# Values once per token pair, a staggered padded attention, and loads moved into the first stage

## The chip, the cores and the metric

The kernel runs on one core of one Trainium2 chip. The metric is the time of one execution on the device in microseconds, as a median of several runs. Runs of this kernel lie between 5242.09 and 5247.76 us.

## What is computed

The reference is a decoder of four layers over 128 sequences of 64 tokens, 128 features each, in fp32. Each layer has a self attention, a cross attention to a second input `ctx` of the same shape, and a feed-forward part; after each of these twelve parts comes `x = layernorm(x + part(x))`. The parts that the change touches:

- **four attentions with 16 heads of 8 features**: layer 0's self attention (causal) and cross attention, layer 1's cross attention (masked rows) and layer 3's self attention (a relative bias). Each is `softmax(q k^T / sqrt(8) + bias) v` per head, where `v = src @ Wv`, and an output projection (except in the last).
- **layer 2's cross attention**, the padded one, with a single head of 128 features:

```python
scores = einsum('bqd,bkd->bqk', x, ctx) / sqrt(128)
mask   = (idx[None, :, None] >= p) & (idx[None, None, :] >= p)   # p: the length of each sequence
attn   = softmax(where(mask, -1e13, scores), axis=2)
out    = einsum('bqk,bkd->bqd', attn, ctx) @ W + b
```

The other seven parts (a quantised feed-forward part, a linear attention, two layers of routed experts, an RWKV stack, a joint attention and slot experts) are not touched.

## The kernel before, in words

x and ctx lie in SBUF for the whole kernel, features on the 128 partitions, all 8192 tokens along the free axis (`k["x"]`, `k["ctx"]`, 4 MB each). `program` (L3219) first loads thirteen constants, `cols` (the bias vectors), and x and ctx in four pieces each, all from the SyncE queue, waits for everything, and then calls one function per part. Each part opens a block of its own, with a barrier behind it (L42), and begins by loading its weights (L252 to L256 in `mha`).

**`mha` (L176)** works on 32 tiles of 256 tokens (four sequences). Every engine has its own list of steps per tile. `staggered(turns, period, *steps)` (L145) writes all steps of all tiles of one engine in the order of `tile * period + place`; the places are the tables `PLACES` (L152), one per stage. The numbers set only the order in which an engine issues its steps; what starts when is set by semaphores. Engines issue strictly in that order, so a step that waits holds all behind it on its engine. Per tile:

- PE: `project` (keys L290, queries L291), `values` (L299), `scores` in two halves (L314), `transposes` in two halves (L327), `outputs` (row sums L342 and weighted values L349), `project_out` (L357, L359 in two of the stages), `variance` (L364). An fp32 product shows as two passes on PE, a transpose as one.
- ACT: `copy_k` (L406), `copy_queries` (L377), `spread_v` (L418), exponentials (L425), copies of the transposed halves (L391), reciprocals and norms (L243 to L247, L439, L441).
- DVE: `add_bias` (L486), `row_max` (L507), `subtract` (L517), `normalise` (L526), `residual` (L532), `close` (L538 or L540), a copy of a transposed half where there is no bias (L393). `subtract` reads its scores from SBUF (the tile E) in the two stages with a bias and from PSUM in the other two; its second operand, the row maxima, lies in SBUF in all four.
- POOL: `spread_k` (L268) multiplies the keys with a 0/1 pattern into `Kbd`, one block per head.

`values` computes each sequence's values twice, into both halves of the partitions of PSUM, because `Vz`, the tile that `outputs` reads, holds a head's columns in either half and zeros elsewhere; `spread_v` on ACT copies the right columns from PSUM into it, in four instructions of 64 partitions. Three pairs of PSUM banks go round among scores, projections, values and transposes; a step that takes a pair waits for the reader of the pair's last use (`emptied`, L219, `wait_emptied`, L235).

**`padded_attention` (L2134)** works on 16 tiles of 512 tokens, in a loop of eight turns with two tiles each. Ahead of the loop DVE builds the masks of all tiles in two operations over 128x4096 (L2257, L2261). In a turn POOL copies the tiles' x and ctx (L2185, L2186), and each engine does one step for both tiles before its next: scores (L2197), mask, maximum, subtraction, exponential, sum, reciprocal, weighing (L2268 to L2281), transposes (L2204), outputs (L2212), projection (L2219), residual (L2285), mean (L94), centring (L99), square (L104), variance (L108), norm (L113, L116) and close (L121). The next turn's copies wait for the close of this one. SyncE fetches the token-major ctx for the outputs (L2176), a turn at a time.

Of the kernel before, what the change touches and what calls it, by code (L numbers as in the profile page):

```python
# [18 lines left out]
F32 = mybir.dt.float32  # L19
# [125 lines left out]
def staggered(turns, period, *steps):  # L145

    for _, j, m in sorted((m * period + place, j, m) for j, (place, _) in enumerate(steps) for m in range(turns)):
# [5 lines left out]
    "causal": (9.4, {  # L153
# [4 lines left out]
    "plain": (9.4, {  # L158
# [4 lines left out]
    "masked": (9.9, {  # L163
# [3 lines left out]
            "var": 27.0, "ln": 28.6, "close": 36.3}),  # L167
    "relative": (9.9, {
# [4 lines left out]
}  # L173


def mha(nc, k, name, cross, w, col, scale, at, out_mult=1.0, has_wo=True, add_q=False, bias=None,  # L176
        rowmask=None, centred=True):
# [3 lines left out]
    with ExitStack() as ctx:  # L181
# [7 lines left out]
        Kbd = s.sbs("Kbd", [P, NB, 4, S])  # L189
        Vz = s.sbs("Vz", [P, 2, NB, G, 32])  # L190
# [8 lines left out]
        q_ready, k_ready, kbd_ready, v_ready = (s.sem(x) for x in ("q_ready", "k_ready", "kbd_ready", "v_ready"))  # L199
# [19 lines left out]
        emptied = {"S0": [scored[0]], "S1": [scored[1]], "QK": [k_ready, q_ready], "V": [v_ready],  # L219
# [29 lines left out]
        @block.sync  # L249
        def _(sp):  # L250
            for tile, part in zip(W, w):
                sp.dma_start(tile[:], part).then_inc(loaded, 16)  # L252
            if bias is not None:
                sp.dma_start(bias_sb[:], bias).then_inc(loaded, 16)
            if rowmask is not None:
                sp.dma_start(mask_sb[:], rowmask).then_inc(loaded, 16)  # L256

        @block.gpsimd
        def _(pool):
            pool.memset(Vz[0][:], 0.0)  # L260
            pool.memset(Vz[1][:], 0.0).then_inc(zeroed, 1)

            def spread_k(t):
                u = t % 2
# [3131 lines left out]
```

## Time and profile before

| | |
|---|---|
| median of the runs | 5246.8 us (5242.09 to 5247.76) |
| the profiled execution | 5243.72 us, its span 5241.9 us |
| PE busy | 4630.2 us, 88% of the span |
| PE weight loads busy | 2979.8 us, 57% |
| DVE busy | 3517.9 us, 67% |
| ACT busy | 3214.7 us, 61% |
| POOL busy | 1242.5 us, 24% |

The profile is one execution of the kernel. The span runs from its first to its last instruction. Busy shares are averages over twelve stages with different limits, so they say little about any one of them; windows cut the span into stages. The granted clock of TensorE is given as a share of its full speed. Idle time of an engine that isn't the bound costs nothing, and busy PE is not PE at its peak, as its instructions overlap.

### The profile page before, as it was taken

How to read it: one execution, taken by the hardware profiler on the slowest of the kernel's cores; microseconds unless marked ns; L12 is line 12 of the kernel's file. 1: busy time of each engine (PE TensorE's matmuls, PEld its weight loads, DVE VectorE, ACT ScalarE, POOL GpSimd, SP SyncE). 2: the span in 40 equal slices, each digit the busy share in tenths (PEclk: the TensorE clock that was granted, in tenths of full speed). 3: DMA queues.
4: the chain of work that ended last, by engine and by line, in shares of the span. 5: the costliest groups of instructions: out<-in, count | busy, mean ns of one | idle time of the engine just before them, and what ended most of it. 6: DMA issues, size and time to landing. Idle time of an engine off the chain costs nothing. (4 is left out here: it accounts for less than half of the span.)

```text
span 5241.9 us, 103282 instructions
## 1 busy us (share of the span) xinstructions
PE 4630.2 (88%) x39189; PEld 2979.8 (57%) x39189; DVE 3517.9 (67%) x5370; ACT 3214.7 (61%) x5889; POOL 1242.5 (24%) x940
## 2 busy tenths in 40 slices
PE   6989968798978996999999996659988989999887
PEld 4666746566657773444444442346665657777664
DVE  5867867466765334999999983453347976666747
ACT  5867757475664334888888885363336864444356
POOL 1112234212105770000000000107741112222326
PEclk9999989899989998999999998779999999999999
DMA  2000000000021113000000000021130000000110
GB/s 78 2 4 3 2 5 1 4 1 12 3 66 37 52 50 99 1 1 1 1 1 1 1 0 8 25 88 52 53 88 16 2 14 2 2 2 2 52 51 33
DMA packets 121972, 119.55 MB, mean 23 GB/s; under 512 B 19104, under 2 KB 104096, under 8 KB 119712
## 3 DMA queue, kind: packets, MB, share of 16 engines
q1 hardware_dynamic: 104096, 77.38, 4.7%
q0 software_dynamic: 17408, 35.69, 2.3%
q8 instruction: 324, 5.31, 0.4%
q14 instruction: 144, 1.18, 0.1%
HBM read 82.60 MB, written 30.41 MB: 22 GB/s over the span
## 5 line engine op out<-in xcount | busy, mean ns | idle before, releaser
L2185 POOL COPY L_xattn_c<-main_ctx 128x512 f32 x16 | 9.8, 612 | 1412.0 <-DVEq L2251 1274.7
L1292 POOL DMA_INDIRECT L_ffn_xg<-L_ffn_xrows,L_ffn_take x272 | 264.6, 973 | 329.3 <-DVE L_ffn_take L1576 246.6
L1352 PEld LDWEIGHTS L_ffn_ps<-L_ffn_down,L_ffn_mT 128*128 128x128 f32 x1904 | 243.6, 191 | 113.9 <-issue 88.7
L1298 POOL DMA_INDIRECT L_ffn_yrows<-L_ffn_yo,L_ffn_put x272 | 266.5, 980 | 99.0 <-issue 59.7
L1334 PE MATMUL L_ffn_ps<-L_ffn_up,L_ffn_xT 128*128 x544 | 259.3, 559 | 16.9 <-DVE L_ffn_xT L1605 6.6
L1352 PE MATMUL L_ffn_ps<-L_ffn_down,L_ffn_mT 128*128 x1904 | 262.5, 278 | 3.0 <-ACT L_ffn_mT L1435 1.5
L1754 PE MATMUL L_attn_ps<-L_attn_mix,L_attn_wck 128*128 128x512 f32 x512 | 240.7, 592 | 1.9 <-ACT L_attn_rl L1895 1.9
L1770 PE MATMUL L_attn_ps<-L_attn_rl,L_attn_wcv 128*128 128x512 f32 x512 | 240.9, 593 | 0.5 <-ACT L_attn_rl L1899 0.5
L268 POOL TENSOR_TENSOR L_attn_Kbd<-L_attn_Kt,main_head_of_row 128x1024 f32<-128x1024 f32 x64 | 121.3, 1896 | 497.4 <-ACT L_attn_Kt L406 497.4
L268 POOL TENSOR_TENSOR L_xattn_Kbd<-L_xattn_Kt,main_head_of_row 128x1024 f32<-128x1024 f32 x64 | 126.4, 1974 | 471.5 <-ACT L_xattn_Kt L406 471.5
L2363 POOL TENSOR_TENSOR L_xattn_E<-L_xattn_E,L_xattn_rz 128x1024 f32<-128x1024 f32 x64 | 123.8, 1934 | 482.2 <-DVE L_xattn_rz L2581 482.2
L1435 ACT ACTIVATE L_ffn_mT<-L_ffn_ps 128x512 f32<-128x512 f32 x136 | 81.2, 597 | 239.1 <-PE L_ffn_ps L1343 239.1
L1587 DVE TENSOR_TENSOR L_ffn_m<-L_ffn_b,L_ffn_ps 128x512 f32<-128x512 f32 x136 | 93.5, 687 | 182.1 <-PE L_ffn_ps L1334 182.1
L1583 DVE TENSOR_TENSOR L_ffn_m<-L_ffn_sg,L_ffn_ps 128x352 f32<-128x352 f32 x136 | 70.9, 521 | 214.8 <-ACT L_ffn_sg L1425 214.8
L486 DVE TENSOR_TENSOR L_attn_E<-L_attn_ps,L_attn_bias 128x512 f32<-128x512 f32 x256 | 164.4, 683 | 69.5 <-PE L_attn_ps L314 69.5
L425 ACT ACTIVATE L_xattn_E<-L_xattn_E 128x1024 f32<-128x1024 f32 x128 | 134.6, 1052 | 78.5 <-DVE L_xattn_E L517 78.5
L617 POOL TENSOR_SCALAR L_ffn_aq<-L_ffn_aq,L_ffn_qinv 128x512 f32<-128x512 f32 x64 | 126.9, 1999 | 175.2 <-ACT L_ffn_aq L765 175.2
L1770 PEld LDWEIGHTS L_attn_ps<-L_attn_rl,L_attn_wcv 128*128 128x128 f32 x512 | 97.0, 190 | 123.6 <-issue 106.4
L1754 PEld LDWEIGHTS L_attn_ps<-L_attn_mix,L_attn_wck 128*128 128x128 f32 x512 | 92.3, 190 | 129.8 <-issue 94.9
L507 DVE TENSOR_REDUCE L_xattn_mx<-L_xattn_ps 128x16 f32<-128x1024 f32 x128 | 155.5, 1214 | 9.3 <-PE L_xattn_ps L314 9.2
L327 PE MATMUL L_attn_ps<-main_ident,L_attn_E 128*128 128x128 f32 x1024 | 142.5, 283 | 21.4 <-ACT L_attn_E L425 14.8
L517 DVE TENSOR_TENSOR L_xattn_E<-L_xattn_ps,L_xattn_mx 128x1024 f32<-128x1024 f32 x128 | 156.7, 1224 | 4.4
(619 smaller groups left out, 13378.6 us busy)
## 6 DMA issues: line engine op xcount, KB each, us to landing
L_ffn_row_hot<-L_ffn_yrows SPq DMA_DIRECT2D x32, 256.0 KB, 2.8
L_ffn_col_hot<-L_ffn_yrows SPq DMA_DIRECT2D x32, 256.0 KB, 3.3
L_ffn_w<-in_L_ffn_e_W SPq DMA_DIRECT2D x32, 256.0 KB, 4.6
L_ffn_xrows<-L_ffn_xtok SPq DMA_DIRECT2D x42, 192.0 KB, 2.3
L_ffn_xg<-L_ffn_xrows,L_ffn_take POOLq DMA_INDIRECT x272, 2.5
L_ffn_yrows<-L_ffn_yo,L_ffn_put POOLq DMA_INDIRECT x272, 2.3
main_x<-in_xT SPq DMA_DIRECT2D x4, 1024.0 KB, 10.8
main_ctx<-in_ctxT SPq DMA_DIRECT2D x4, 1024.0 KB, 12.8
```

The source lines that it names most:

```text
L268: pool.tensor_tensor(Kbd[u][:], Kt[u][:].rearrange("p (b o k) -> p b o k", b=NB, o=1).to_broadcast([P, NB, 4, S]), k["head_of_row"][:].rea ...
L327: m = pe.transpose(to[:, j // 4, (j % 4) * P:(j % 4 + 1) * P], E[t % 2][:, row:row + 2, :], k["ident"][:])
L425: act.activation(e, e, ACT.Exp).then_inc(exp_ready[half], 1)
L486: b = dve.tensor_tensor(E[t % 2][:, 8 * at:8 * at + 8, :].rearrange("p (a h) k -> p a (h k)", a=2), pair(f"S{half}", t)[:, g, :].rearrange ...
L507: dve.tensor_reduce(mx[t % 2][:, 16 * half:16 * half + 16], score_rows(half, t), AX, ALU.max) \
L517: dve.tensor_tensor(E[u][:, rows, :], score_rows(half, t), mx[u][:, rows].rearrange("p (a o) -> p a o", o=1).to_broadcast([P, 16, S]), ALU ...
L1292: pool.indirect_dma_start(xg[t % RING][:], None, xrows, bass.IndirectOffsetOnAxis(ap=take[:, t:t + 1], axis=0)) \
L1298: pool.indirect_dma_start(yrows, bass.IndirectOffsetOnAxis(ap=put[:, t:t + 1], axis=0), yo[t % RING][:], None).then_inc(scattered[t % RING ...
L1334: g = pe.matmul(ps[u][:, 0, 0:F], xT[u][:], up[:, bass.ds(at, F)], start=True, stop=True)
L1352: g = pe.matmul(ps[1][:, 3, 0:P], mT[u][0:rows[a], a * P:(a + 1) * P], down[0:rows[a], bass.ds(at + a * P, P)], start=(a == 0), stop=(a == ...
L1754: r = pe.matmul(ps[:, 5 + a % 2, :], wck[:, at(m)[0], a * P:(a + 1) * P], mix[:], start=True, stop=True)
L1770: r = pe.matmul(ps[:, 7, :], wcv[:, at(m)[0], a, :], rl[:, a, :], start=(a == 0), stop=(a == FT - 1))
```

## The change

**Values once.** `values` multiplies 128 tokens (two sequences) at a time, one product of 128x128 by 128x128, into all partitions: two products per tile in place of eight. ACT's `copy_v` copies the result to a new SBUF tile `Vt` (128x256), and POOL's new `spread_v` copies columns from `Vt` into `Vz` in eight instructions of 64 partitions by 64 elements. POOL issues `spread_v` and `spread_k` in a staggered order, each waiting for the other's last one to have been written. A values bank is free once `Vt` is written (`vt_ready`). All four tables of places are new.

**Padded attention.** The loop of eight turns is replaced by a staggered order over 16 tiles, as in the other stages. The weight W and the bias are centred once, which takes the place of the mean and the centring per tile. The masks are made per tile on DVE. The weighing moves from DVE to POOL. POOL's copies of x and ctx are gone. The token-major ctx has a ring of four buffers.

**Loads.** `program` waits for six constants and `cols` alone. x in eight pieces, the other seven constants and ctx are issued by the first stage, behind its own loads; its `project` waits for a piece of x on every fourth tile.

```diff
 PLACES = {
-    "causal": (9.4, {
-            "QK": 0.0, "V": 3.1, "S0": 5.6, "bias0": 10.8, "max0": 10.9, "sub0": 10.9, "exp0": 12.0, "T0": 12.7,
...
+    "causal": (9.2, {
+            "QK": 0.0, "V": 1.0, "S0": 2.9, "bias0": 5.6, "max0": 9.5, "sub0": 9.6, "exp0": 11.6, "T0": 11.2,
...
+            "y": 21.9, "sq": 26.9, "var": 27.6, "ln": 29.0, "close": 30.5, "vz": 3.7}),
+    "plain": (8.9, {
...
+    "masked": (8.9, {
...
+    "relative": (9.2, {
...
+FIRST = ("ident", "avg", "center", "head_of_row", "head_of_col", "misc")
+LATER = ("iota", "ticket", "before", "ones", "resets", "dump", "rank")
+X_PIECES = 8
...
+            if arriving is not None:
+                x_loaded, rest_loaded, d = arriving
+                for q, piece_loaded in enumerate(x_loaded):
+                    c = slice(q * T // X_PIECES, (q + 1) * T // X_PIECES)
+                    sp.dma_start(xres[:, c], d["xT"][:, c]).then_inc(piece_loaded, 16)
+                for n in LATER:
+                    sp.dma_start(k[n][:], d["const_" + n]).then_inc(rest_loaded, 16)
+                for q in range(4):
+                    c = slice(q * T // 4, (q + 1) * T // 4)
+                    sp.dma_start(k["ctx"][:, c], d["ctxT"][:, c]).then_inc(rest_loaded, 16)
+                sp.wait_ge(rest_loaded, 16 * (len(LATER) + 4))
...
             def spread_k(t):
                 u = t % 2
+                if issued["v"]:
+                    pool.wait_ge(v_ready, issued["v"])
                 pool.wait_ge(k_ready, t + 1)
...
+            def spread_v(t):
+                u = t % 2
+                pool.wait_ge(vt_ready, t + 1)
+                if t >= 2:
+                    pool.wait_ge(zo_mm, t - 1)
+                pool.wait_ge(kbd_ready, issued["kbd"])
+                for b2 in range(2):
+                    v = Vt[u][64 * b2:64 * b2 + 64, :, :].rearrange("p a (g c) -> p a g c", c=32)
+                    for hp in range(2):
+                        for side in range(2):
+                            c = 8 * (2 * hp + side)
+                            z = pool.tensor_copy(Vz[u][64 * side:64 * side + 64, hp, b2:NB:2, :, c:c + 8], v[:, :, :, c:c + 8])
+                z.then_inc(v_ready, 1)
...
             def project(t):
                 wait_emptied(pe, "QK", t)
+                if arriving is not None and t * CT % (T // X_PIECES) == 0:
+                    pe.wait_ge(arriving[0][t * CT // (T // X_PIECES)], 16)
...
             def values(t):
...
-                for b in range(NB):
-                    c = t * CT + b * S
-                    for side in range(2):
-                        v = pe.matmul(to[64 * side:64 * side + 64, 0, b * P:(b + 1) * P], src[:, c:c + S], W[2][:],
-                                      start=True, stop=True)
+                for bp in range(NB // 2):
+                    c = t * CT + bp * P
+                    v = pe.matmul(to[:, 0, bp * P:(bp + 1) * P], src[:, c:c + P], W[2][:], start=True, stop=True)
                 v.then_inc(v_mm, 1)
...
-            def spread_v(t):
+            def copy_v(t):
                 act.wait_ge(v_mm, t + 1)
                 if t >= 2:
-                    act.wait_ge(zo_mm, t - 1)
...
+                    act.wait_ge(v_ready, t - 1)
+                act.activation(Vt[t % 2][:], pair("V", t)[:, 0, 0:CT].rearrange("p (a c) -> p a c", c=P), ACT.Copy) \
+                    .then_inc(vt_ready, 1)
...
 def padded_attention(nc, k, d, col):
...
+            def weigh(t):
+                u = t % 2
+                pool.wait_ge(rz_ready, t + 1)
+                pool.tensor_tensor(E[u][:], E[u][:], rz[u][:].rearrange("p (a o) -> p a o", o=1).to_broadcast([P, NP, S]),
+                                   ALU.mult).then_inc(p_ready, 1)
...
+            staggered(NT, 4.4, (0.0, scores), (12.4, turn), (13.6, outputs), (14.3, project_out),
+                      (18.1, variance))
...
+            staggered(NT, 4.4, (6.4, exponentials), (8.1, copy_turned), (11.3, copy_heads),
+                      (13.8, square), (16.1, rstd))
...
+            def make_mask(t):
...
+                dve.tensor_tensor(masks[u][:], iota_k[:].rearrange("p (o c) -> p o c", o=1).to_broadcast([P, NP, S]),
+                                  by_pair(lengthf[:, pairs]), ALU.is_ge).then_inc(far_ready, 1)
+                dve.wait_ge(far_ready, t + 1)
+                dve.tensor_tensor(masks[u][:], masks[u][:], by_pair(qm[:, pairs]), ALU.mult).then_inc(mask_ready, 1)
...
+            staggered(NT, 4.4, (4.2, make_mask), (7.0, add_mask), (8.0, row_max), (8.4, subtract),
+                      (9.1, row_sum), (17.1, residual), (25.1, close))
...
-                sp.wait_ge(first, n + 16)
+                sp.wait_ge(first, 16 * (len(FIRST) + 1))
```

## Rows read from the trace of the kernel before

**Rows 1.** Stages by window: us, then busy us (count) of PE, PEld, DVE, ACT, POOL, PEclk

```profile
0.00:30.10 30.10, 0.00 (x0) 0.00 (x0) 0.00 (x0) 0.00 (x0) 0.20 (x4) 1.00 0.80 307
...
3238.00:3416.90 178.90, 111.42 (x640) 62.19 (x640) 78.40 (x148) 54.90 (x113) 21.47 (x32) 0.72 0.08 24
```

**Rows 2.** The same view, 22 tiles of each attention stage, in their order

```profile
97.62:310.27 212.65, 210.65 (x3392) 146.79 (x3388) 176.12 (x221) 170.49 (x331) 41.68 (x22) 1.00 0.01 2
426.40:627.32 200.92, 200.11 (x3336) 140.07 (x3336) 157.57 (x177) 145.96 (x309) 46.20 (x22) 1.00 0.01 2
1247.96:1461.21 213.25, 211.80 (x3392) 148.22 (x3392) 157.58 (x177) 142.53 (x287) 41.66 (x22) 1.00 0.01 2
4021.52:4235.77 214.25, 201.53 (x3348) 138.67 (x3344) 202.26 (x243) 172.65 (x331) 41.79 (x22) 1.00 0.01 2
```

**Rows 3.** The same view, one turn of the padded attention's loop, and its outputs

```profile
3335.34:3355.84 20.50, 13.67 (x80) 7.53 (x80) 8.66 (x18) 6.70 (x14) 2.74 (x5) 0.75 0.09 26
...
3340.60:3344.28 3.68, 3.68 (x34) 3.56 (x33) 0.00 (x0) 1.04 (x3) 0.00 (x0) 0.50 0.00 0
```

**Rows 4.** Timeline of the start (start, duration), and one load to landing

```profile
main_avg<-in_const_avg SPq DMA_DIRECT2D x1, 64.0 KB, 1.9
...
6.88 0.43 SPq L3236 DMA_DIRECT2D main_cols<-in_cols  x1
...
30.12 0.33 SPq L252 DMA_DIRECT2D L_attn_w<-in_L_attn_WQ  x1
...
37.47 1.20 PE L290 MATMUL L_attn_ps<-main_x,L_attn_w 128*128 128x256 f32 x2
```

**Rows 5.** Timeline of PE within one tile of the second stage

```profile
562.26 0.59 PE L291 MATMUL L_xattn_ps<-main_x,L_xattn_w 128*128 128x256 f32 x2
562.79 1.09 PE L299 MATMUL L_xattn_ps<-L_xattn_w,main_ctx 128*64 128x128 f32 x16
563.81 1.09 PE L327 MATMUL L_xattn_ps<-main_ident,L_xattn_E 128*128 128x128 f32 x8
564.74 0.60 PE L357 MATMUL L_xattn_ps<-L_xattn_On,L_xattn_w 128*128 128x256 f32 x2
565.18 1.07 PE L327 MATMUL L_xattn_ps<-main_ident,L_xattn_E 128*128 128x128 f32 x8
```

**Rows 6.** Groups by line (busy us, mean ns | idle before), PE, gather stage

```profile
L2721 PE MATMUL L_gather_ps<-L_gather_w,main_x 128*128 128x128 f32 x96 | 12.8, 276 | 0.0
```

**Rows 7.** Groups by line, ACT, the stretch of the first stage in rows 2

```profile
L418 ACT ACTIVATE L_attn_Vz<-L_attn_ps 64x128 f32<-64x128 f32 x88 | 23.9, 272 | 2.5 <-PE L_attn_ps L299 1.1
...
L406 ACT ACTIVATE L_attn_Kt<-L_attn_ps,L_attn_bk 128x256 f32<-128x256 f32 x22 | 10.4, 474 | 13.4 <-PE L_attn_ps L290 13.4
```

**Rows 8.** Groups by line, POOL, whole span

```profile
L268 POOL TENSOR_TENSOR L_attn_Kbd<-L_attn_Kt,main_head_of_row 128x1024 f32<-128x1024 f32 x64 | 121.3, 1896 | 497.4 <-ACT L_attn_Kt L406 497.4
...
L3389 POOL MEMSET const-float32-0.0<- 128x1 f32 x1 | 0.1, 99 | 0.2 <-issue 0.2
...
L2185 POOL COPY L_xattn_c<-main_ctx 128x512 f32 x16 | 9.8, 612 | 1412.0 <-DVEq L2251 1274.7 <-DVE main_x L121 137.2
...
L2692 POOL TENSOR_TENSOR L_gather_half<-L_gather_D 128x512 f32<-128x512 f32 x16 | 20.4, 1273 | 5.1 <-DVE L_gather_D L2835 5.1
```

**Rows 9.** Line 538, the closing product: ns min/median/max, first and last start us

```profile
L538 DVE TENSOR_TENSOR main_x<-L_xattn_r,L_xattn_rs x32: 414/416/1882, 399.1 to 674.0; 128x256 f32<-128x256 f32 x32
L538 DVE TENSOR_TENSOR main_x<-L_attn_r,L_attn_rs x32: 415/1454/1458, 3993.6 to 4288.4; 128x256 f32<-128x256 f32 x32
```

**Rows 10.** Timeline of DVE, the first of two whole-batch mask operations

```profile
3242.66 4.42 DVE L2257 TENSOR_TENSOR L_xattn_masks<-L_xattn_iota_k,L_xattn_lengthf 128x4096 f32<-128x4096 f32 x1
```

**Rows 11.** Groups by line, padded attention

```profile
L2273 DVE TENSOR_TENSOR L_xattn_E<-L_xattn_E,L_xattn_mx 128x256 f32<-128x256 f32 x16 | 6.8, 424 | 0.5
...
L99 DVE TENSOR_TENSOR L_xattn_ln_xc<-L_xattn_ln_r,L_xattn_ps 128x512 f32<-128x512 f32 x16 | 11.0, 687 | 4.2 <-PE L_xattn_ps L94 3.4
...
L108 PE MATMUL L_xattn_ps<-L_xattn_ln_sq,main_avg 128*128 128x512 f32 x32 | 17.7, 645 | 2.8 <-ACT L_xattn_ln_sq L104 2.8
```

More of the change, by code:

```diff
@@ L2137, in padded_attention @@
     CT = 512
[L2138 removed]
+    NB, NP, NT, RING = CT // S, CT // P, T // CT, 4
     SCALE = float(P) ** -0.5
@@ new lines, in _, with scores @@
+            pe.matmul(ps[:, 7, 0:1], k["center"][:], cols[:, col["L2_xattn_b"]:col["L2_xattn_b"] + 1], start=True, stop=True) \
+                .then_inc(b_mm, 1)
+            pe.wait_ge(weights, 1)
+            def scores(t):
+                if t >= 2:
+                    pe.wait_ge(masked, t - 1)
+                for b in range(NB):
+                    bp, b2 = divmod(b, 2)
+                    c = t * CT + b * S
+                    m = pe.matmul(ps[64 * b2:64 * b2 + 64, t % 2, bp * S:(bp + 1) * S], xres[:, c:c + S], cres[:, c:c + S],
+                                  start=True, stop=True)
+                m.then_inc(s_mm, 1)
@@ new lines, in turn, with outputs @@
+            def turn(t):
+                pe.wait_ge(p_ready, t + 1)
+                if t >= 1:
+                    pe.wait_ge(pt_ready, t)
+                for j in range(2):
+                    m = pe.transpose(ps[:, 2, j * P:(j + 1) * P], E[t % 2][:, 2 * j:2 * j + 2, :], ident[:])
+                m.then_inc(t_mm, 1)
+            def outputs(t):
+                u = t % 2
+                pe.wait_ge(pt_ready, t + 1)
+                pe.wait_ge(ct_loaded[t % RING], 64 * (t // RING + 1))
+                if t >= 1:
+                    pe.wait_ge(at_ready, t)
+                for j in range(2):
+                    for b2 in range(2):
+                        for half in range(2):
+                            m = pe.matmul(ps[:, 3 + half, (2 * j + b2) * S:(2 * j + b2 + 1) * S],
+                                          ct[t % RING][64 * half:64 * half + 64, j, b2, :],
+                                          PT[u][64 * half:64 * half + 64, j, 64 * b2:64 * b2 + 64], start=True, stop=True)
+                m.then_inc(o_mm, 1)
@@ new lines, in project_out, with variance @@
+            def project_out(t):
+                pe.wait_ge(at_ready, t + 1)
+                if t >= 1:
+                    pe.wait_ge(r_ready, t)
+                pe.matmul(ps[:, 5, :], W[:], at[t % 2][:], start=True, stop=True).then_inc(y_mm, 1)
+            def variance(t):
+                pe.wait_ge(sq_ready, t + 1)
+                if t >= 1:
+                    pe.wait_ge(ln_ready, t)
+                pe.matmul(ps[:, 6, :], k["avg"][:], sq[t % 2][:], start=True, stop=True).then_inc(var_mm, 1)
@@ new lines, in copy_turned, with copy_heads @@
+            def copy_turned(t):
+                act.wait_ge(t_mm, t + 1)
+                if t >= 2:
+                    act.wait_ge(o_mm, t - 1)
+                act.activation(PT[t % 2][:].rearrange("p j c -> p (j c)"), ps[:, 2, 0:2 * P], ACT.Copy).then_inc(pt_ready, 1)
+            def copy_heads(t):
+                act.wait_ge(o_mm, t + 1)
+                if t >= 2:
+                    act.wait_ge(y_mm, t - 1)
+                for half in range(2):
+                    m = act.activation(at[t % 2][:].rearrange("p (j h c) -> p j h c", j=2, h=2)[:, :, half, :],
+                                       ps[:, 3 + half, 0:4 * S].rearrange("p (j c) -> p j c", j=2), ACT.Copy)
+                m.then_inc(at_ready, 1)
@@ L3221, in program @@
         s = Scope(nc, ctx, "main")
[L3222 to L3224 removed]
+        k = {n: s.sb(n, list(d["const_" + n].shape)) for n in FIRST + LATER}
         k["x"], k["ctx"] = s.sb("x", [P, T]), s.sb("ctx", [P, T])
@@ L3227, in program @@
         k["neghalf"], k["eps5"], k["eps6"] = (k["misc"][:, j:j + 1] for j in range(3))
-        first = s.sem("first_loads")
+        first, rest_loaded = s.sem("first_loads"), s.sem("rest_loaded")
+        x_loaded = [s.sem(f"x_loaded{q}") for q in range(X_PIECES)]
         with nc.Block() as block:
```

252 lines of the change are left out of this document (105 added, 147 removed), and 28 rows, old and new, of the table PLACES.

## The prediction

> **What bounds the kernel now.** The program is a row of stages with a barrier after each, so I did not read shares over the whole span but cut it by stage [rows 1]: every row is one stage, and what a part of the change is worth must come out of its own row. Three kinds of stage are touched.
>
> The loads at the start fill 30.10 us in which no compute engine works. For the four attention stages made by `mha` I took stretches that begin and end at a start of the POOL's spread of the keys, so that the 22 POOL instructions in each are 22 tiles [rows 2]. A tile costs 212.65/22 = 9.67 us in the first stage, 9.13 in the second, 9.69 in the third, 9.74 in the fourth. In the first three PE is busy 99% of the stretch, at a granted clock of 1.00: TensorE is the bound there, and work that leaves it shortens the tile. In the fourth PE is busy 201.5 and DVE 202.3 of 214.25 us: neither is full, they wait for one another.
>
> The padded attention takes 178.9 us. One turn of its loop, two tiles in lock step, is 20.50 us with PE busy 13.67, DVE 8.66, ACT 6.70 and POOL 2.74, at a mean clock of 0.75, while in the 3.68 us of its outputs PE is busy throughout at 0.50 [rows 3]. That is the lower of the two levels, 1.2 and 2.4 GHz; PE had been idle most of the time before. No engine is the bound, the chain through one pair of tiles is.
>
> **Part 1, the loads.** SP issues the last small constant's load at 6.88, then x and ctx; the first stage's own loads go out only at 30.12, and its first projection starts at 37.47 [rows 4], 7.35 us later. After the change six constants and `cols` are waited for instead of thirteen, `cols`, x and ctx. `cols` was the fourteenth of loads issued some 0.47 us apart; as the seventh it goes out at about 6.88 - 7 x 0.47 = 3.6 us. A small constant lands 1.9 us after its issue [rows 4]; with 0.5 for the issue itself and the barrier (an estimate) the stage begins near 6.0, and its first projection is due at 6.0 + 7.35 = 13.35: **-24.1 us**. Moved with it are 19 issues on SP behind the weights (8 of x, 7 of constants, 4 of ctx), about 9 us in which SP has nothing else to do until the stage ends 300 us later; a piece of x serves four tiles, 38 us of work, and all 8 MB took under 23 us before. Only the first piece can be late. It is issued right behind the bias; between no delay and 2 us I take 0.6: **-23.5**, with ends at -22 and -24.
>
> **Part 2, values once.** Before, `values` multiplies each 64 tokens twice, once into each half of the partitions: 16 passes, from 562.79 to the next operation's start at 563.81, 1.02 us a tile [rows 5]. After, there are 4 passes of 128 tokens by 128 columns. The gather stage has exactly that form: 96 passes in 12.8 us [rows 6], 0.133 each, so 4 cost 0.53, and the tile loses 1.02 - 0.53 = 0.49 of PE. From the eight transposes of the same form, which with their lead-in take 0.93 (563.81 to 564.74) [rows 5], 4 would cost 0.47, a gain of 0.55. The new form also has the array shape of the projections before it. Two such passes take 0.53 where the shape changes next and 0.44 where it does not (562.26 to 562.79, 564.74 to 565.18) [rows 5], 0.09 more to win at best. So 0.49 to 0.65 of PE; I take 0.49.
>
> ACT loses four spreads of 64 rows (0.27 each, 1.09 a tile) and gets one 128x256 copy like that of the keys (0.47) [rows 7]. It was busy 7.75 of 9.67 us in the first stage and was no bound: nothing, under PE.
>
> POOL gets what ACT loses: eight copies of 64 rows by 64 elements behind 1.90 us for the keys [rows 8]. No row has that form. From below 0.10 us each (the one-column memset), from above 0.61 (a 128x512 copy). I take 0.2, by element count far nearer the lower: 1.6 us a tile, POOL at 3.5 of 9.2. Where it stays under PE it costs nothing by itself. The keys of the next tile queue behind the spread of the values, and PE's scores wait for those keys; the spread is short beside the 7 us that POOL idles now in each tile, which cover it.
>
> What it can cost is DVE's time. The same 128x256 product of two SBUF operands takes 0.416 in the second stage (once 1.882) and 1.454 in the fourth, where it meets POOL's 1.90 us; the form of its rows is the same [rows 9]. So a DVE instruction with both operands in SBUF is held by POOL, here by 1.04 us. In the first and fourth stages two subtractions per tile have that form, in the fourth and second the closing product; in the third none. The new orders place these anew. The hold that the fourth has now may also end. I price the change in holds from -1.0 to +2.1 a tile in the fourth, 0 to +2.1 in the first, and take nothing net: DVE has 9.67 - 8.0 = 1.7 us to spare in the first [rows 2].
>
> By the Trainium skill, "SBUF — State Buffer", section "Who interferes with whom", a DVE instruction with two SBUF inputs and a POOL instruction that reads SBUF exclude each other for the whole of an instruction. The trace agrees in that the long product appears only under POOL. By that rule every copy added is one more thing to be held by; this is rival (a) below.
>
> The order written for each engine changes as well, with four new sets of places. Such an order costs nothing on PE unless PE waits in it. I followed PE's order in each stage: each scores step finds keys, queries and an emptied pair of banks that are due within some tenths of a microsecond of its turn, so waits of 0.1 to 0.3 can come in. Sum: 0.49 x 32 tiles x 4 stages = **-62.7**, less 2 for such waits: **-61**; ends -83 (0.65 everywhere) and +7 (the holds of rival (a), with 0.49 gained in the second and third stages).
>
> **Part 3, padded attention.** The masks are no longer built ahead: DVE spends 4.42 us twice before the first tile [rows 10], starting at 3242.66. The copies of x and ctx on POOL, the mean matmul and the centring go. Sixteen tiles follow one another instead of eight lock-stepped pairs, so the tile is set by its dearest engine. DVE: 8.66/2 = 4.33, less the weighing moved to POOL (0.42, the form of the subtraction) and the centring (0.69), plus two mask operations of the 0.42 form: 4.06 [rows 3, 11]. ACT: 3.35. POOL: the weighing, between the 0.42 that it cost DVE and the 1.27 of a 128x512 product on POOL [rows 8]; I take 0.9. PE: 13.67 for a pair [rows 3] less 4 passes of the mean, the form of the variance at 0.55 a pass (17.7/32) [rows 11], is 11.5, 5.7 a tile at a mean clock of 0.75; scaled with the clock 4.3 at 1.00 and 8.6 at 0.50. I take **5.0 us a tile**: DVE's 4.06 with one hold by the weighing (0.9), PE's 4.3 below it, at the level of 1.00 that the fourth attention stage was granted with PE not quite full [rows 2]. Bounds: 4.06, and 7.1, midway between 5.7 and 8.6, with PE mostly at the low level.
>
> The stage: 6 us to the first scores, 15 x 5.0, 18 for the last tile's own chain (20.50 is what a pair takes, and two steps of it are gone), 1.5 to the barrier: 100.5 us, **-78**. With 4.06 it is -92, with 7.1 -47.
>
> **Sum.** 5243.7 (the profiled execution, 1.8 over its span) - 23.5 - 61 - 78 = 5081. The median shown is 3.1 us above that execution, so the forecast for a median is **5084**.
>
> **Rivals.** (a) Each hold of DVE by POOL falls on the bound. In the fourth stage two subtractions a tile, 1.04 each, cost up to 2.1 us where DVE is already as full as PE; in the first 8.0 + 2.1 = 10.1 exceeds 9.67. For: the closing product shows it today in every tile of the fourth stage. Against: one phase repeats, POOL idles 7 of 9.7 us, and a hold shifts the later instruction out of the way. If the fourth loses 1.0 and the first 0.2 a tile where each was to gain 0.49: (1.49 + 0.69) x 32 = 70 us, **5154**.
>
> (b) PE in the padded stage stays at the low clock because it idles between the steps, as its clock shows now [rows 3]; 7.1 us a tile, 31 us more: **5115**. Against: with 7 us of PE in a tile of 7 it would not idle.
>
> (c) Everything meets the better bound: 24 + 83 + 92: 5247 - 199 = **5048**.
>
> (d) On the other side: POOL becomes the bound of `mha`. Its place is `spread_v`, its price the copy. POOL's tile is 1.9 + 8c. The two other parts give 101 us, 0.79 a tile over 128 tiles, on a mean of 9.56; so the kernel is slower than now from 1.9 + 8c = 10.35, c = 1.06 us. For: the copies take rows from one half of the partitions to the other, eight elements at a time, which no row prices, and a 128x512 product on POOL takes 1.27 [rows 8]. Against: it has 512 columns, these have 64. At c = 1.27 a tile is 12.1, 2.5 more: 5247 - 101 + 320 = **5466**.
>
> **Chances.** Forecast 0.52, its own range 5062 to 5108; (a) 0.15; (b) 0.13; (c) 0.13; (a) and (b) together, 5185, 0.03; (d) 0.04. I leave out (d), the pair, and the outer part of (a): 5040 to 5155. A difference of about 0.2%, 10.5 us, can be told from none. All cases but (d) are faster by more: 0.95; 0.04 slower; 0.01 for a (d) that just cancels the rest.
>
> **What would show it.** The first projection near 14 us. In `mha` four passes of values in about 0.5 us, tiles of 9.2, 8.65, 9.2 and 9.25 with PE still near 99% in three stages; if instead DVE's subtractions rise from 1.22 to 2 us, (a) holds. POOL's eight copies in under 2 us a tile, or (d) is near. The padded stage near 100 us with 5 us between tiles and a clock near 1.00; lower, and (b) holds. Wrong altogether if PE's idle time in `mha` grows by what the values give up.

## The result, and the profile after

The kernel takes **5056.9 us** in the median (5043.4 to 5066.2, 8 runs) against 5245.7 (5242.1 to 5249.4, 8 runs): a ratio of 0.9639, 95% interval 0.9628 to 0.9649. The forecast was 5084 in 5040 to 5155. The profiled execution took 5060.7 us, 183.0 less than that of before. The barriers between stages make it easy to see where they went; a stage runs here from its first load to the next stage's.

| stage | before | after | change | forecast |
|---|---|---|---|---|
| loads | 30.1 | 5.7 | -24.4 | -23.5 |
| causal attention (first) | 334.8 | 330.9 | -3.9 | |
| plain (second) | 310.4 | 298.7 | -11.6 | |
| masked (third) | 330.2 | 306.6 | -23.6 | |
| relative (fourth) | 334.4 | 306.5 | -28.0 | |
| the four together | | | -67.1 | -61 |
| padded attention | 178.8 | 83.1 | -95.7 | -78 |
| everything else | | | +4.2 | 0 |

The stages that were not touched differ by up to some 8 us between profiled executions (the last, `slot_combine`, took 149 us in some and 157 in others), which can be a part of the spread of the runs; why they do stays open.

Windows of the changed kernel (columns as in [rows 1]): the loads, 22 tiles of each attention stage, the padded stage and its steady part.

```profile
0.00:5.67 5.67, 0.00 (x0) 0.00 (x0) 0.00 (x0) 0.00 (x0) 0.21 (x5) 1.00 0.20 44
74.35:283.38 209.03, 199.84 (x3160) 147.60 (x3152) 204.40 (x221) 152.13 (x265) 97.39 (x199) 1.00 0.01 2
394.79:587.12 192.33, 184.01 (x3083) 137.24 (x3082) 152.34 (x179) 132.86 (x243) 82.46 (x198) 1.00 0.01 2
1207.03:1401.37 194.34, 194.34 (x3128) 144.03 (x3124) 157.13 (x177) 124.14 (x221) 82.52 (x199) 1.00 0.01 2
3862.61:4055.60 192.99, 183.32 (x3080) 138.07 (x3079) 189.77 (x243) 157.96 (x264) 121.84 (x199) 1.00 0.01 3
...
3177.92:3261.03 83.11, 68.17 (x610) 42.42 (x610) 62.28 (x150) 52.64 (x113) 10.18 (x16) 0.87 0.19 53
...
3201.30:3243.90 42.60, 42.40 (x419) 26.65 (x418) 41.84 (x99) 34.80 (x77) 6.75 (x11) 1.00 0.22 64
```

A tile costs 9.50, 8.74, 8.83 and 8.77 us where it cost 9.67, 9.13, 9.69 and 9.74 [rows 2]. Only the masked stage has PE busy throughout. In the causal stage PE is at 96% and DVE at 98%: DVE's 204.4 us were 176.1 before, although it got no work.

The start, as a timeline (start, duration), to be read against [rows 4]: the first projection comes at 13.24 us, 7.57 behind the weights' first load, and waits for no piece of x.

```profile
5.67 0.33 SPq L259 DMA_DIRECT2D L_attn_w<-in_L_attn_WQ  x1
...
7.93 3.91 SPq L268 DMA_DIRECT2D main_x<-in_xT  x8
...
13.24 1.20 PE L332 MATMUL L_attn_ps<-main_x,L_attn_w 128*128 128x256 f32 x2
```

PE's timeline in a masked tile. From one start to the next, the variance (L404) takes 0.54, the keys' projection (L332) and the queries' (L333) 0.43 each, the four passes of values (L340) 0.54.

```profile
1302.04 0.70 PE L404 MATMUL L_xattn_ps<-L_xattn_sq,main_avg 128*128 128x256 f32 x2
1302.58 0.59 PE L332 MATMUL L_xattn_ps<-main_ctx,L_xattn_w 128*128 128x256 f32 x2
1303.01 0.59 PE L333 MATMUL L_xattn_ps<-main_x,L_xattn_w 128*128 128x256 f32 x2
1303.44 0.61 PE L340 MATMUL L_xattn_ps<-L_xattn_w,main_ctx 128*128 128x128 f32 x4
1303.98 0.85 PE L382 MATMUL L_xattn_ps<-L_xattn_PT,main_head_of_col 128*32 128x256 f32 x12
```

A causal tile, all engines' timelines, shows two things at once. DVE's subtraction (L551) starts while POOL spreads the keys (L292) and takes 2.69 us; others of the same form take 1.22. And the lines form a ring: keys spread, scores (L354), output projection (L397, after 0.28 us of waiting for the held DVE, as in 12 of the 22 tiles), variance (L404), the norm's logarithm on ACT (L252), the copy of the next keys behind it (L445), keys spread, 9.51 us later.

```profile
150.65 2.69 DVE L551 TENSOR_TENSOR L_attn_E<-L_attn_E,L_attn_mx 128x1024 f32<-128x1024 f32 x1
...
150.37 1.89 POOL L292 TENSOR_TENSOR L_attn_Kbd<-L_attn_Kt,main_head_of_row 128x1024 f32<-128x1024 f32 x1 [4.51 <-issue]
...
159.88 1.89 POOL L292 TENSOR_TENSOR L_attn_Kbd<-L_attn_Kt,main_head_of_row 128x1024 f32<-128x1024 f32 x1 [4.52 <-issue]
...
152.36 1.09 PE L354 MATMUL L_attn_ps<-L_attn_Kbd,L_attn_Qt 32*64 32x256 f32 x16
153.73 0.70 PE L397 MATMUL L_attn_ps<-L_attn_On,L_attn_w 128*128 128x256 f32 x2 [0.28 <-DVE L_attn_On L560]
...
157.82 0.59 PE L404 MATMUL L_attn_ps<-L_attn_sq,main_avg 128*128 128x256 f32 x2
...
158.45 0.48 ACT L252 ACTIVATE L_attn_rs<-L_attn_ps,main_misc 128x256 f32<-128x256 f32 x1 [1.65 <-PE L_attn_ps L404]
...
159.28 0.46 ACT L445 ACTIVATE L_attn_Kt<-L_attn_ps,L_attn_bk 128x256 f32<-128x256 f32 x1
```

In the relative stage the groups by line show the hold on both sides. The closing product (L572), 1.45 us before in most tiles [rows 9], is down to 0.45; the subtractions (L551) average 1.44, and POOL's spread of the keys (L292) takes 2.79.

```profile
L551 DVE TENSOR_TENSOR L_attn_E<-L_attn_E,L_attn_mx 128x1024 f32<-128x1024 f32 x45 | 64.7, 1437 | 0.8
...
L572 DVE TENSOR_TENSOR main_x<-L_attn_r,L_attn_rs 128x256 f32<-128x256 f32 x22 | 9.9, 450 | 0.0
...
L292 POOL TENSOR_TENSOR L_attn_Kbd<-L_attn_Kt,main_head_of_row 128x1024 f32<-128x1024 f32 x23 | 64.2, 2791 | 64.4 <-issue 64.4
```

The padded stage, timeline of PE from the scores of one tile to those of the next, POOL's weighing (L2222) and DVE's closing product (L2387):

```profile
3208.98 0.69 PE L2240 MATMUL L_xattn_ps<-main_ctx,main_x 128*64 128x64 f32 x16
...
3212.86 0.69 PE L2240 MATMUL L_xattn_ps<-main_ctx,main_x 128*64 128x64 f32 x16
...
3211.43 0.61 POOL L2222 TENSOR_TENSOR L_xattn_E<-L_xattn_E,L_xattn_rz 128x256 f32<-128x256 f32 x1 [3.28 <-DVE L_xattn_rz L2377]
3211.62 0.97 DVE L2387 TENSOR_TENSOR main_x<-main_x,L_xattn_rs 128x512 f32<-128x512 f32 x1
```

3.88 us from scores to scores. Over the steady part PE is busy 42.40 of 42.60 us and DVE 41.84, at a granted clock of 1.00; over the whole stage the clock is 0.87.

### The profile page after: what moved, and what is told of

It is laid out like the page before. It is cut to its first block and busy times, and to the rows that moved or that the text cites. A ratio compares the mean times of both kernels' runs of the same rounds, so it can differ in the third digit from the quotient of the medians.

```text
span 5058.8 us, 100763 instructions
## 1 busy us (share of the span) xinstructions
PE 4503.6 (89%) x37623; PEld 2951.8 (58%) x37623; DVE 3509.3 (69%) x5372; ACT 3119.1 (62%) x5505; POOL 1539.9 (30%) x1948
## 5 line engine op out<-in xcount | busy, mean ns | idle before, releaser
L2222 POOL TENSOR_TENSOR L_xattn_E<-L_xattn_E,L_xattn_rz 128x256 f32<-128x256 f32 x16 | 10.2, 636 | 1338.0 <-DVE L_xattn_rz L2377 1338.0
L292 POOL TENSOR_TENSOR L_attn_Kbd<-L_attn_Kt,main_head_of_row 128x1024 f32<-128x1024 f32 x64 | 147.8, 2309 | 242.0 <-issue 226.0
L292 POOL TENSOR_TENSOR L_xattn_Kbd<-L_xattn_Kt,main_head_of_row 128x1024 f32<-128x1024 f32 x64 | 121.2, 1893 | 301.2 <-issue 278.7
L551 DVE TENSOR_TENSOR L_attn_E<-L_attn_E,L_attn_mx 128x1024 f32<-128x1024 f32 x128 | 210.3, 1643 | 2.3
L310 POOL COPY L_attn_Vz<-L_attn_Vt 64x64 f32<-64x64 f32 x512 | 167.5, 327 | 37.9 <-ACT L_attn_Vt L452 7.7
L459 ACT ACTIVATE L_attn_E<-L_attn_E 128x1024 f32<-128x1024 f32 x128 | 134.8, 1053 | 47.7 <-DVE L_attn_E L551 47.6
## 6 DMA issues: line engine op xcount, KB each, us to landing
main_ctx<-in_ctxT SPq DMA_DIRECT2D x4, 1024.0 KB, 11.5
```

The costliest lines, as they stand in the source:

```text
L292: pool.tensor_tensor(Kbd[u][:], Kt[u][:].rearrange("p (b o k) -> p b o k", b=NB, o=1).to_broadcast([P, NB, 4, S]), k["head_of_row"][:].rea ...
L310: z = pool.tensor_copy(Vz[u][64 * side:64 * side + 64, hp, b2:NB:2, :, c:c + 8], v[:, :, :, c:c + 8])
L459: act.activation(e, e, ACT.Exp).then_inc(exp_ready[half], 1)
L551: dve.tensor_tensor(E[u][:, rows, :], score_rows(half, t), mx[u][:, rows].rearrange("p (a o) -> p a o", o=1).to_broadcast([P, 16, S]), ALU ...
```

## The experiments

### Values or order: two halves of the change

The changed kernel with the old tables of places (here and below a line of a table stands as it is in the kernel, and `...` marks what is left out):

```diff
 PLACES = {
-    "causal": (9.2, {
-            "QK": 0.0, "V": 1.0, "S0": 2.9, "bias0": 5.6, "max0": 9.5, "sub0": 9.6, "exp0": 11.6, "T0": 11.2,
...
+    "causal": (9.4, {
+            "QK": 0.0, "V": 3.1, "S0": 5.6, "bias0": 10.8, "max0": 10.9, "sub0": 10.9, "exp0": 12.0, "T0": 12.7,
...
+            "y": 22.2, "sq": 24.6, "var": 24.5, "ln": 30.7, "close": 30.8, "vz": 20.3}),
...
```

> The changed kernel with the four tables of places of the kernel before (the spread of the values put 2.4 behind the spread of the keys). Theory A: the four passes of values give 0.49 us of PE a tile and nothing more; what the masked and the relative stage won beyond that comes from the new order on PE, in which the 128-row steps stand together. Then PE is busy 9.09, 8.6, 9.14 and 8.67 us a tile in the four stages, the masked stage takes about 314 us (306.6 in the changed kernel, 330.2 before) and the sum of the four is 10 to 25 us longer than in the changed kernel, unless holds of DVE by POOL add more. Rival B: the values themselves give 0.8 us a tile, by freeing the steps around them; then the masked stage stays at 305 to 308 us with the old order too.

5105.9 us, ratio 0.9736 (0.9720 to 0.9753). Windows of 22 tiles in the four stages:

```profile
72.86:279.69 206.83, 204.31 (x3136) 139.63 (x3132) 177.69 (x221) 152.85 (x266) 102.36 (x198) 1.00 0.01 2
395.68:594.40 198.72, 189.77 (x3077) 132.53 (x3075) 158.63 (x176) 127.89 (x243) 85.64 (x198) 1.00 0.01 2
1215.83:1415.92 200.09, 199.31 (x3126) 143.13 (x3125) 157.52 (x177) 124.75 (x221) 82.50 (x198) 1.00 0.01 2
3883.97:4099.39 215.42, 192.00 (x3088) 130.84 (x3084) 203.52 (x243) 153.52 (x265) 102.36 (x198) 1.00 0.01 2
```

Tiles of 9.40, 9.03, 9.10 and 9.79. The masked stage takes 314.5 us: theory A. Of its 0.86 a tile, 0.60 came with the values and 0.26 with the order. The four stages together are 45 us longer than in the changed kernel, not 10 to 25; theory A had left holds out of this, and 31 of the 45 are the relative stage's. With the old tables the values take 21.8 us off the four stages of the kernel before; the other 45.3 of the 67.1 come with the new tables. The relative stage wins nothing at all from the values (9.79 after 9.74): its closing product is still held, 1.41 us in the mean. The causal stage is *shorter* with the old order than with the new one (327.4 us against 330.9). PE's timeline in its masked tile shows what the order is worth:

```profile
1302.82 0.70 PE L404 MATMUL L_xattn_ps<-L_xattn_sq,main_avg 128*128 128x256 f32 x2
1303.44 1.07 PE L382 MATMUL L_xattn_ps<-L_xattn_PT,main_head_of_col 128*32 128x256 f32 x16
...
1305.34 0.70 PE L332 MATMUL L_xattn_ps<-main_ctx,L_xattn_w 128*128 128x256 f32 x2
1305.88 0.59 PE L333 MATMUL L_xattn_ps<-main_x,L_xattn_w 128*128 128x256 f32 x2
```

The variance stands alone between steps on parts of the array and takes 0.62, the keys behind the outputs 0.54. Where they stand together, as above, they take 0.54 and 0.43.

The other half, the kernel before with the new tables and nothing else:

> The kernel before with the four new tables of places alone; values still in sixteen passes, still spread by ACT. Theory A: PE's busy time falls by some 0.3 us a tile in the masked stage (from 9.63 to about 9.33, the stage from 330 to about 320 us), because the keys' and queries' projections and the variance stand together (0.43 in place of 0.54, 0.53 and 0.63), with values still at 1.03. Rival B: the order gives nothing by itself, 9.6 a tile and 328 to 332 us.

5530.2 us, ratio 1.0550 (1.0529 to 1.0572); the masked stage takes 466 us. Both theories fell. One of ACT's waits in 22 masked tiles (us, times, longest):

```profile
ACT L_xattn_Vz L418 <- PE L_xattn_ps L349: 59.9, 22, 3.4
```

In the old kernel ACT's spread of the values waits for the outputs of two tiles earlier, and in the new order that wait stands ahead of nearly all that ACT has to do in a tile. In the changed kernel ACT copies the values out at once and POOL does the waiting. So the tables alone cost 284 us, and what the two halves are worth does not add up. That it is this wait is read from the trace and was not tried by itself: ACT's exponentials stand behind the spread and PE's transposes wait for them, 52 us in the 22 tiles; ACT waits longer in one other place (65 us, for the output projection), which comes later in the tile.

### The causal stage

> The changed kernel with one place changed in the causal stage: ACT copies the keys ahead of the norm's logarithm (place 1.3 for 2.0), so that POOL spreads them about 1 us earlier. Theory A: the causal stage is bound by DVE, because one subtraction a tile starts under the spread of the keys and is held 1.3 to 1.5 us. With the meeting gone the subtraction's mean falls from 1.86 to under 1.4 us, the tile from 9.50 to 9.1 us, the stage from 330.9 to about 318 us, the kernel by about 13 us. Rival B: the hold only moves to the copies of the values or to the other subtraction; the mean stays over 1.7 and the tile over 9.4. Rival C: the holds go and the tile stays, because PE's own order waits for something else.

```diff
-            "T1c": 18.1, "kc": 2.0, "kbd": 1.7, "qc": 4.0, "vc": 7.3, "ZO": 19.5, "z": 25.7, "norm": 23.6,
+            "T1c": 18.1, "kc": 1.3, "kbd": 1.7, "qc": 4.0, "vc": 7.3, "ZO": 19.5, "z": 25.7, "norm": 23.6,
```

5048.3 us, ratio 0.9627 (0.9611 to 0.9643). Window of 22 causal tiles:

```profile
71.35:272.99 201.64, 196.78 (x3129) 146.52 (x3128) 178.46 (x222) 156.32 (x265) 88.43 (x199) 1.00 0.01 2
```

The causal stage falls from 330.9 to 320.2 us, its tile to 9.17, and the subtraction to 1.22 us. As theory A says. But the edit shortens the ring too, as the norm's two activations no longer stand in it. The next run parts the two.

> The changed kernel, its places untouched, with POOL's spread of the keys cut into four instructions of a quarter each. Theory A: a hold lasts as long as the one instruction that holds, so DVE slips in after a quarter (0.5 us): the causal subtraction's mean falls from 1.86 to under 1.5 us, the causal tile from 9.50 to 9.1 to 9.25; in the relative stage the tile falls by 0.1 to 0.4. Four instructions add 0.1 to 0.3 us to POOL's tile, which costs nothing. Rival B: POOL keeps the hold from one instruction to the next while it has more to do; the subtraction stays at 1.8 to 2.0 and the tile at 9.5.

```diff
-                pool.tensor_tensor(
-                    Kbd[u][:],
-                    Kt[u][:].rearrange("p (b o k) -> p b o k", b=NB, o=1).to_broadcast([P, NB, 4, S]),
...
+                for b in range(NB):
+                    m = pool.tensor_tensor(
+                        Kbd[u][:, b:b + 1, :, :],
...
+                m.then_inc(kbd_ready, 1)
```

5152.9 us, ratio 0.9812 (0.9797 to 0.9827). Window of 22 causal tiles, groups by line there, and POOL's four pieces in a timeline:

```profile
78.00:319.98 241.98, 207.88 (x3140) 153.68 (x3132) 178.89 (x221) 151.75 (x265) 115.28 (x265) 0.96 0.01 2
...
L293 POOL TENSOR_TENSOR L_attn_Kbd<-L_attn_Kt,main_head_of_row 128x256 f32<-128x256 f32 x89 | 74.8, 869 | 121.8 <-issue 121.8
...
L553 DVE TENSOR_TENSOR L_attn_E<-L_attn_E,L_attn_mx 128x1024 f32<-128x1024 f32 x44 | 53.9, 1226 | 0.8
...
156.84 3.38 POOL L293 TENSOR_TENSOR L_attn_Kbd<-L_attn_Kt,main_head_of_row 128x256 f32<-128x256 f32 x4 [4.95 <-issue]
```

The subtraction is free of holds (1.23 for 1.86), as theory A says, and the tile rises from 9.50 to 11.00 us, as neither says. Now DVE gets in first and POOL's pieces wait: a tile's keys take 3.38 us in place of 1.89 (0.44 of this is the four pieces' own, as they take 2.33 in the masked stage, where nothing holds them). The tile grew by 1.50, the keys by 1.49, and PE's scores wait 32.6 us in the 22 tiles for them. So the causal tile was set by the ring through the keys, and "DVE is the bound" was wrong: a held DVE costs there the 0.28 us that the output projection waits for it in 12 of 22 tiles; in the other ten the scores wait up to 0.4 us for ACT's copy of the values. The relative tile, which theory A had fall by 0.1 to 0.4, rose from 8.77 to 10.21 us in the same way: PE's scores wait 38.9 us in its 22 tiles.

### The hold by itself

`ties_settled`, below, has a causal tile without a hold. To it a POOL product was added whose result nobody reads:

```diff
+                if name in ("L0_attn", "L1_xattn"):
+                    pool.wait_ge(kbd_ready, t + 1)
+                    pool.tensor_tensor(
+                        spare[:],
...
+                        .to_broadcast([P, NB, 4, S]), ALU.mult).then_inc(again, 1)
```

(Not shown: POOL's spread of the values and, two tiles on, ACT's copy of the keys wait until this product is over.)

> The kernel ties_settled with one more POOL product a tile in the causal and in the masked stage: the spread of the keys again, into a spare tile that nobody reads, right behind the first. No engine but POOL gets work, and the keys are as early as before; only the spread of the values comes 1.9 us later, with more than a tile in hand. Without it the causal tile is 8.846 us (PE busy throughout, DVE 8.0) and the masked one 8.833. Theory A: a hold of DVE by POOL costs time only past what DVE has to spare; the causal subtraction, with both operands in SBUF, falls under the spare product and takes 2 to 3 us for 1.22, DVE comes to 9.2 to 9.9 us, and the causal tile to 9.2 to 9.9. In the masked stage every DVE instruction reads one operand from PSUM: no hold, 8.83 still. Rival B: a hold shifts the later instruction out of the way and the causal tile stays under 9.0. Rival C: POOL's work slows DVE whatever its operands; then the masked tile grows as well.

5031.7 us in one run. Windows of 22 causal and 22 masked tiles, then DVE's subtraction by line, in most of the causal and in all the masked ones, and PE's longest waits in the causal ones:

```profile
71.14:276.59 205.45, 194.97 (x3127) 145.39 (x3125) 193.19 (x221) 153.72 (x265) 149.03 (x221) 1.00 0.01 2
1184.92:1378.97 194.05, 194.05 (x3124) 143.83 (x3120) 156.88 (x177) 123.85 (x220) 124.12 (x221) 1.00 0.01 2
```

```profile
L563 DVE TENSOR_TENSOR L_attn_E<-L_attn_E,L_attn_mx 128x1024 f32<-128x1024 f32 x42 | 68.1, 1622 | 0.7
...
L563 DVE TENSOR_TENSOR L_xattn_E<-L_xattn_ps,L_xattn_mx 128x1024 f32<-128x1024 f32 x45 | 55.1, 1225 | 1.5
```

```profile
PE L_attn_ps L407 <- DVE L_attn_On L572: 9.3, 8, 1.2
```

The causal tile is 9.34 (8.85 without), the masked one 8.82 (8.83). That is theory A's tile, and rivals B and C fall; but DVE does 8.8 us of work a tile, not 9.2, and is busy 94%. The price is paid in one place: `normalise` is queued behind the held subtraction, and PE's output projection waits for it, 1.2 us in 8 tiles. Which of the two waits depends on which starts first; here the subtraction started first, 0.29 us ahead, and POOL's product took 2.75 us for 1.89:

```profile
164.86 1.29 DVE L563 TENSOR_TENSOR L_attn_E<-L_attn_E,L_attn_mx 128x1024 f32<-128x1024 f32 x1
...
165.15 2.75 POOL L301 TENSOR_TENSOR L_attn_spare<-L_attn_Kt,main_head_of_row 128x1024 f32<-128x1024 f32 x1
```

By the Trainium skill, "SBUF — State Buffer", section "Who interferes with whom", a DVE instruction with at most one SBUF input, outside the 2-port perf modes, does not contend with POOL, and where two do contend the order of issue decides which of them blocks. The trace agrees on both: the masked subtraction reads PSUM and stays at 1.22, and the causal one is held where it starts second and holds POOL where it starts first.

### Two versions that beat the changed kernel

> The changed kernel with two places changed: the causal stage's copy of the keys at 1.3 as in causal_keys_early, and in the relative stage the second bias at 11.1 for 9.9, so that DVE's first subtraction runs ahead of it and is over when POOL begins to spread the keys. Theory A: in the relative stage the spread of the keys (2.80 us where undisturbed ones take 1.89) and the second subtraction (1.67 for 1.22) hold one another, and PE's scores wait 0.35 us a tile for these keys; with the meeting gone the spread falls to 1.9, the tile from 8.79 to 8.35 to 8.45 and the stage from 306.5 to 293 to 297 us. With the causal stage at 320 us the kernel takes 5034 to 5042 us. Rival B: the first bias or the row maximum takes the place of the hold, or PE's scores wait for the ring of banks; the stage stays at 303 to 308 us.

```diff
-            "S1": 8.7, "bias1": 9.9, "max1": 13.1, "sub1": 13.4, "exp1": 17.7, "T1": 17.8, "T0c": 19.2,
+            "S1": 8.7, "bias1": 11.1, "max1": 13.1, "sub1": 13.4, "exp1": 17.7, "T1": 17.8, "T0c": 19.2,
```

5044.3 us, ratio 0.9611 (0.9598 to 0.9624). Window of 22 relative tiles, and POOL's keys by line there:

```profile
3852.64:4036.74 184.10, 182.09 (x3080) 136.44 (x3079) 181.83 (x242) 157.00 (x265) 100.10 (x199) 1.00 0.01 3
```

```profile
L292 POOL TENSOR_TENSOR L_attn_Kbd<-L_attn_Kt,main_head_of_row 128x1024 f32<-128x1024 f32 x23 | 43.5, 1893 | 63.1 <-issue 63.1
```

Theory A: keys of 1.89, a tile of 8.37, a stage of 295.5 us, PE busy 99%. The kernel is 2 us above the range given for it.

PE's waits in 22 plain tiles of the changed kernel had shown something odd: some tiles wait, and not the same way.

```profile
PE L_xattn_ps L354 <- ACT L_xattn_PT L431: 5.1, 15, 0.3
PE L_xattn_ps L397 <- ACT L_xattn_rs L252: 2.6, 4, 0.7
```

`staggered` sorts by `tile * period + place`. With a period of 8.9 the places 26.7 of `y` and 0.0 of `QK` fall together, as do 33.6 of `var` and 6.9 of `S1`; which comes first is then settled by the last digit of a product, tile by tile.

> The kernel both_places with four places moved by 0.1, where two steps of one engine fell on the same place of the staggered order, so that rounding had decided tile by tile which came first. Causal stage: the copy of the values 7.2 (ahead of the reciprocal), the variance 27.5 (ahead of the projections). Plain stage: the output projection 26.8 (behind the projections), the variance 33.5 (ahead of the second scores). Theory A: the uneven tiles come from these ties; plain tiles with the variance ahead of the second scores take 8.21 us in the trace, the others 8.64 to 9.59; causal tiles with the copy of the values first take 9.00 and the others 9.37. Then the plain tile falls from 8.73 to 8.2 to 8.3 and its stage from 296.5 to 279 to 285 us, the causal tile from 9.165 to 8.83 to 9.0 and its stage from 321 to 311 to 317 us; the kernel takes 5015 to 5030 us. Rival B: the short plain tiles only gave back what a long neighbour lost; the mean stays at 8.6 to 8.75 and the kernel at 5035 to 5045 us.

```diff
-            "T1c": 18.1, "kc": 1.3, "kbd": 1.7, "qc": 4.0, "vc": 7.3, "ZO": 19.5, "z": 25.7, "norm": 23.6,
-            "y": 21.9, "sq": 26.9, "var": 27.6, "ln": 29.0, "close": 30.5, "vz": 3.7}),
+            "T1c": 18.1, "kc": 1.3, "kbd": 1.7, "qc": 4.0, "vc": 7.2, "ZO": 19.5, "z": 25.7, "norm": 23.6,
+            "y": 21.9, "sq": 26.9, "var": 27.5, "ln": 29.0, "close": 30.5, "vz": 3.7}),
...
-            "kbd": 1.8, "qc": 4.2, "vc": 5.1, "ZO": 20.7, "z": 26.3, "norm": 23.2, "y": 26.7, "res": 27.7,
-            "sq": 32.6, "var": 33.6, "ln": 36.8, "close": 42.4, "vz": 13.1}),
+            "kbd": 1.8, "qc": 4.2, "vc": 5.1, "ZO": 20.7, "z": 26.3, "norm": 23.2, "y": 26.8, "res": 27.7,
+            "sq": 32.6, "var": 33.5, "ln": 36.8, "close": 42.4, "vz": 13.1}),
```

**5016.0 us, ratio 0.9565 (0.9552 to 0.9578)**, 40.9 us below the changed kernel's median. Windows of 22 causal and 22 plain tiles:

```profile
71.03:265.66 194.63, 194.63 (x3131) 145.56 (x3133) 176.45 (x221) 155.02 (x266) 98.31 (x199) 1.00 0.01 2
371.05:551.92 180.87, 180.87 (x3081) 135.27 (x3081) 151.25 (x177) 136.44 (x243) 82.49 (x198) 1.00 0.01 3
```

8.85 and 8.22 us a tile with PE busy throughout; stages of 310.4 and 283.0 us. Theory A, the causal stage a little better than it said.

### The padded stage

The new operations in the old lock step, `staggered` replaced by a function that sorts by pair of tiles, then place, then tile:

```diff
+def paired(turns, *steps):
+    for _, _, u, j, m in sorted((m // 2, place, m % 2, j, m) for j, (place, _) in enumerate(steps) for m in range(turns)):
+        steps[j][1](m)
```

> The changed kernel with the padded stage's steps issued in lock step for two tiles at a time, as in the kernel before, in place of the staggered order; the operations are those of the changed kernel. Theory A: most of the 96 us that this stage won comes from the order: a pair's chain of some 16 to 17 us (20.50 before, less the mean, the centring and POOL's copies) times eight and 8 us ahead give 135 to 145 us for the stage, against 83 in the changed kernel and 179 before, at a mean granted clock near 0.75. Rival B: the removed operations are what counts; the stage is under 105 us.

5166.6 us in one run. Window of the stage:

```profile
3175.30:3366.30 191.00, 114.73 (x610) 63.37 (x610) 60.97 (x150) 54.98 (x113) 9.46 (x16) 0.58 0.08 23
```

191 us, 12 longer than before the change, with the granted clock at 0.58; Theory A on the cause, but far over its 135 to 145. A pair takes some 23 us from scores to scores, for 17. Some 26 us of the stage are PE's waits for ACT or DVE to have read the one bank that each product now has, where a pair had two. The masks, built ahead of the loop before, stand in DVE's chain now, 1.6 us a pair, some 13 in all. PE is also busy some 14 us a pair, where 13.67 [rows 3] less the mean would be 11.5: the clock over a pair is 0.57 to 0.59, for 0.75; what this adds to the chain was not parted from the rest. The order is worth 108 us with these operations, but this lock step is not that of before. An estimate without the bank waits and the masks leaves it 152 us, still 69 above the staggered stage: most of the 96 us come from the order, and how much from the removed operations stays open.

> The changed kernel with the weighing of the padded stage back on DVE, behind the reciprocal. Theory A: the stage is bound by PE at 3.88 us a tile with DVE just as full (3.9); moving the weighing adds 0.42 to DVE and ends the hold of its closing product (0.97 to 0.68): 4.0 us a tile, the stage 2 to 3 us longer, 85 to 87 us. Rival B: the holds by POOL were worth more, 0.9 a tile; then the stage gets no longer than now.

```diff
-            staggered(NT, 4.4, (9.7, weigh))
...
-                      (9.1, row_sum), (17.1, residual), (25.1, close))
+                      (9.1, row_sum), (9.2, weigh), (17.1, residual), (25.1, close))
```

The stage takes 85.2 us, 2.1 longer (the kernel 5055.6 us in one run). Timeline of DVE, two closing products a tile apart:

```profile
3235.14 0.68 DVE L2381 TENSOR_TENSOR main_x<-main_x,L_xattn_rs 128x512 f32<-128x512 f32 x1
...
3239.19 0.68 DVE L2381 TENSOR_TENSOR main_x<-main_x,L_xattn_rs 128x512 f32<-128x512 f32 x1
```

4.05 us a tile, 0.68 for the unheld product: theory A. POOL's weighing held DVE by 0.29 us a tile.

## Why the prediction was right and where it was not

The total lies inside the range of 5040 to 5155, 27 us under the forecast and 5 us below the forecast's own range of 5062 to 5108. Each part went the forecast way; how the largest two came about did not.

- **Loads**: -23.5 forecast, -24.4 measured. The stage began at 5.67 (6.0), the first projection came at 13.24 (13.35 without the 0.6 for x, which was not needed).
- **Values**: the four passes take 0.54 (0.53 forecast), POOL's copies 0.23 each where undisturbed (0.2), and 0.32 to 0.34 in the causal and the relative stage. The even -0.49 in all four stages failed: -0.17, -0.39, -0.86, -0.97 a tile. The sum came out near (-67.1 for -61) by luck, because missed steps cancelled in it: the prediction gave all of it to the values and nothing to the order, and with the old tables the values were worth 21.8 us (`values_old_order`), the new tables the other 45.3.
  - "Such an order costs nothing on PE unless PE waits in it" was wrong. The order alone makes 0.26 us of the masked tile, as the variance, the keys and the queries stand together; the prediction had allowed 0.09 "at best" for this, from one pair of steps.
  - "I take nothing net" for the holds was wrong stage by stage. The relative stage lost its hold on the closing product (1.41 to 0.45 us between the old order and the new) and got a smaller one on the subtraction (1.44 for 1.22); the causal stage got a new one. Rival (a) had its place right there and its mechanism half right: it let the hold fall on a full DVE, but the tile was set by a ring through the keys, which the prediction did not look for. Following one engine's order finds what is late on that engine, not a ring through three.
- **PE near 99% in three stages**: only in the masked one. In the causal stage the ring, in the plain one ties in the order, and the wait for a bank that went with them, kept PE at 96%.
- **Padded**: -78 forecast, -95.7 measured, outside its own bound of -92. First scores at 6.5 us (6), the last tile's chain 20.1 (18); the tile was mis-sized, 5.0 for 3.88 in the steady part, and from the first scores to the last 55.6 us passed for 75. The "one hold by the weighing (0.9)" measured 0.29, as POOL's product takes 0.61 and DVE's starts 0.19 us into it. DVE's own 4.06 was too high as well: without the hold it does a tile in 3.6 us, since back to back an operation that takes 0.41 can be followed by the next after 0.33; the bound of -92 rested on this 4.06. PE measured 3.88 where the scaled mean had given 4.3. That the order matters was assumed and not argued; `padded_pairs` bears it out. The clock came to 1.00 in the steady part (0.61 ahead of it), so rival (b) fell.
- Rival (d) fell: 0.23 us a copy against the 1.06 from which it would decide.

## What to carry to other kernels

Cost a change stage by stage, and where engines issue in a fixed order, look for the ring: from one step of the last engine back to itself a tile later, through every wait. The tile can't be shorter than the longest such ring, whatever each engine's busy share says; a held instruction counts as busy. A two-input SBUF operation on DVE and POOL's work should be given different places in the tile, and no two steps of an engine the same place.

## What was not expected of the hardware

- The same two passes of 128x128 by 256 columns take 0.43 us on PE, from start to start, between steps of the same array shape, 0.53 or 0.54 with a step on parts of the array on one side, and 0.62 between two of those.
- A quarter of POOL's 128x1024 product takes 0.61 us undisturbed, in the plain and the masked stage of `keys_in_four` (0.47 would be a quarter of 1.89), and cutting it turned a hold of DVE into a longer one of POOL.
